# A perceiver block in float32: the subtraction that gives the low parts of the context rows, on VectorE instead of GpSimd

## What was changed

Both subtractions move from the end of GpSimd's step to the end of VectorE's. They keep their operands, the wait for the high part and the signal; VectorE is at index `s + 1`, so it waits for `s + 2`.

```diff
@@ gpsimd, step(s, r), last part
-                if 0 <= r + 1 < NP:
-                    i = s + 1
-                    gp.wait_ge(x_hi_ready, i + 1)
-                    both = x_hl[:, (r + 1) % RING]
-                    gp.tensor_tensor(both[:, :, A_LO], xh[:, (r + 1) % 2, :, 0:P], both[:, :, A_HI].bitcast(F32), ALU.subtract)
-                    gp.tensor_tensor(both[:, :, DC:DC + CX - 1], xh[:, (r + 1) % 2, :, P:ONE],
-                                     both[:, :, P:ONE].bitcast(F32), ALU.subtract).then_inc(x_split, 1)
@@ vector, step(s, r), after the statistics of the rows of r + 2
+                if 0 <= r + 1 < NP:
+                    dve.wait_ge(x_hi_ready, s + 2)
+                    both = x_hl[:, (r + 1) % RING]
+                    dve.tensor_tensor(both[:, :, A_LO], xh[:, (r + 1) % 2, :, 0:P], both[:, :, A_HI].bitcast(F32), ALU.subtract)
+                    dve.tensor_tensor(both[:, :, DC:DC + CX - 1], xh[:, (r + 1) % 2, :, P:ONE],
+                                      both[:, :, P:ONE].bitcast(F32), ALU.subtract).then_inc(x_split, 1)
```

## What the kernel has to compute

```python
xn = layernorm(ctx, ln_x_g, ln_x_b)                  # 12544 x 192
ln = layernorm(layernorm(x), ln_l_g, ln_l_b)         # 128 x 256
q  = rmsnorm(heads(ln @ Wq.T)) * 64**-0.5            # 4 heads of 64
k, v = heads(concat([xn @ Wkv.T, ln @ Wlkv.T]))      # k is rms-normed too
p  = softmax(where(mask, q @ k.T, -max))
x  = x + (p @ v) @ Wo.T + bo
x  = x + top1_experts(layernorm(x))                  # 8 experts, hidden 512
x  = x + top2_experts(layernorm(x))
```

## The kernel as it stood

| what | value |
|---|---|
| time, median of 3 runs | 397.76 us (396.96 to 397.76) |
| span of the profiled execution | 395.9 us |
| busy: PE, DVE, ACT, POOL | 372.8, 257.3, 292.8, 284.2 us |
| TensorE busy, granted clock, 20 to 40 us | 13.45 of 20 us, 0.61 |
| the two subtractions, L397 and L398, means | 0.69 us (150 to 250 us) and 0.89 us (whole run) |

### Profiler output for the unedited kernel

One profiled execution on the slowest core, in us unless ns is written; L12 is line 12 of the kernel. 1 busy time (PEld: TensorE's weight loads), 2 busy tenths in 40 slices (PEclk: granted clock), 3 DMA queues, 4 the chain that ended last, 5 costly groups with the idle time before them and its releaser, 6 DMA issues. The chain is left out here.

```text
span 395.9 us, 8666 instructions
## 1 busy us (share of the span) xinstructions
PE 372.8 (94%) x2572; PEld 339.2 (86%) x2572; DVE 257.3 (65%) x752; ACT 292.8 (74%) x553; POOL 284.2 (72%) x282
## 2 busy tenths in 40 slices
PE   7439999999999999999999999999999999997996
PEld 6138999999999999999999999999999788987996
DVE  5087877877787787777778777777875433335532
ACT  1046888898888889888888988888897725881784
POOL 2078788888888888888888888888886341675274
PEclk9957999999999999999999999999999999998999
DMA  7044433344433434544330110111000000000000
GB/s 260 0 147 147 122 103 99 117 146 146 143 121 78 119 122 146 146 133 138 86 100 20 40 40 25 35 40 40 2 1 2 0 2 2 0 3 0 2 2 13
DMA packets 21317, 28.55 MB, mean 72 GB/s; under 512 B 1443, under 2 KB 16692, under 8 KB 21300
## 3 DMA queue, kind: packets, MB, share of 16 engines
q1 hardware_dynamic: 20432, 27.73, 23.2%
q10 hardware_dynamic: 868, 0.61, 0.5%
HBM read 28.20 MB, written 0.13 MB: 72 GB/s over the span
## 5 line engine op out<-in xcount | busy, mean ns | idle before, releaser
L580 DVE TENSOR_TENSOR e_lo<-e_f,e_hi 128x512 fp32r<-128x512 f32 x98 | 68.2, 696 | 71.3 <-ACT e_hi L442 65.9
L385 POOL TENSOR_TENSOR k_rs<-k_ms,minus_half 128x8 f32<-128x8 f32 x49 | 80.9, 1650 | 33.5 <-DVE k_ms L617 33.5
L449 ACT ACTIVATE e_f<-bank,bias 128x512 f32<-128x512 f32 x98 | 66.8, 681 | 13.3 <-PE bank L834 12.7
L442 ACT ACTIVATE e_hi<-e_f 128x512 fp32r<-128x512 f32 x98 | 61.8, 630 | 1.6
L481 ACT ACTIVATE x_hl<-xh 128x382 fp32r<-128x382 f32 x49 | 25.7, 524 | 45.7 <-DVE xh L632 43.8
L389 POOL TENSOR_TENSOR kn<-k_sb,k_rs 128x512 f32<-128x512 f32 x49 | 51.2, 1046 | 6.5
L834 PE MATMUL bank<-q_hi,kT_hi 128*128 128x256 f32 x196 | 55.3, 282 | 0.3 <-DVE q_lo L610 0.3
L834 PE MATMUL bank<-q_lo,kT_hi 128*128 128x256 f32 x196 | 55.2, 282 | 0.0
L834 PE MATMUL bank<-q_hi,kT_lo 128*128 128x256 f32 x196 | 54.8, 280 | 0.2 <-DVE kT_lo L622 0.2
L849 PE MATMUL bank<-wk_hi,xT 128*128 128x256 f32 x196 | 52.2, 288 | 1.3 <-ACT xT L476 1.3
L849 PE MATMUL bank<-wk_lo,xT 128*128 128x256 f32 x196 | 51.8, 285 | 0.0
(11 more groups left out here) (177 smaller groups left out, 979.8 us busy)
## 6 DMA issues: line engine op xcount, KB each, us to landing
x_in<-in_ctx SPq DMA_DIRECT2D x49, 192.0 KB, 2.4
w<-in_L_attn_W SPq DMA_DIRECT2D x8, 1024.0 KB, 6.1
w<-in_L_ffn_W SPq DMA_DIRECT2D x8, 1024.0 KB, 6.2
w<-in_wkvT SPq DMA_DIRECT2D x1, 512.0 KB, 4.9
w<-in_wlkvT SPq DMA_DIRECT2D x1, 512.0 KB, 6.2
w<-in_wqT ACTq DMA_DIRECT2D x1, 256.0 KB, 5.1
woT<-in_woT ACTq DMA_DIRECT2D x1, 256.0 KB, 6.0
x_nat<-in_x SPq DMA_DIRECT2D x1, 128.0 KB, 2.4
```

The costliest lines, as they stand in the source:

```text
L385: gp.tensor_tensor(k_rs[:], k_ms[:], minus_half[:, 0:2 * H], ALU.pow).then_inc(k_rs_ready, 1)
L442: act.activation(e_hi[:, j], e_f32[:, j], ACT.Copy).then_inc(e_hi_ready, 1)
L449: act.activation(e_f32[:, j], S_BANK[j][:], ACT.Exp, bias=b).then_inc(probs_ready, 1)
L580: dve.tensor_tensor(e_lo[:, j], e_f32[:, j], e_hi[:, j].bitcast(F32), ALU.subtract).then_inc(e_split, 1)
```

## Expected

The prediction took TensorE to bound the kernel where the change acts. With the loop just fitting at 5.8 us a step and a start-up gain of 0.2 us, it forecast 397.5 us, range 396.4 to 401.8.

## On the chip

Slower: a run takes 0.63% more time than it did.

| | before | after |
|---|---|---|
| median of 20 runs each, us | 397.56 (395.95 to 399.1) | 400.57 (396.71 to 401.61) |
| ratio, 95% interval | | 1.0063 [1.0044, 1.0083] |
| span of the profiled execution, us | 395.9 | 397.3 |
| busy DVE, POOL, us | 257.3, 284.2 | 303.5, 220.6 |

The account below looks back on a forecast made before the run.

Parts of the forecast that it names:

- no change to speak of: Whole kernel: the time stays within 0.2% of the kernel before, chance 0.45.
- a loop that loses 0.1 us a step: Loop: if the ring takes 5.9 us, TensorE pays about 4.5 us after 0.5 us of slack; time 402.2 us.
- TensorE bounds the loop and is full at full clock.: Loop, 180 to 240 us: TensorE is busy all 60 us at clock 1.00, about 5.8 us a step.
- The two instructions leave GpSimd, and TensorE never waited for them in the loop.: Some 45 steps: two subtractions leave GpSimd; they were waited for only twice, both times in the start-up.
- VectorE and GpSimd exclude each other: Loop: the subtractions come due about 0.2 us after kn starts, wait until it ends near 184.0, finish near 184.5.
- The ring of e_lo: Loop: e_lo to k_rs 2.55 us, k_rs and kn 2.8, subtractions 0.55, less about 0.1 overlap: 5.8 us, barely fitting.
- In the start-up the sum is a gain of 0.2 us.: Start-up: the second row's split is no longer delayed, VectorE's weights come about 0.4 us later; net gain 0.2 us.
- the wait of 9.4 us for the first subtractions: Start-up, kernel before: 9.4 us of the wait for the subtractions stand before the first subtraction could begin.

## Afterwards

### Why the prediction was wrong

The measured time was slower by 0.63%, where no change to speak of was the likeliest case, though 400.57 us lies inside the range of 396.4 to 401.8 us: that the range holds it is luck, for its upper part stood for a loop that loses 0.1 us a step, which did not come. **The main cause lies in the start-up: TensorE reaches the first scores early, stands idle for 1.6 us waiting for q's low part, and in most executions its granted clock then falls from 1.00 to 0.50 under the scores; that is 1.5 of the 2.5 us.** With the move made in the start-up alone, the kernel took 399.63 us against 397.12 us. In that trace, from the first score product to the first product with exponentials, 5.40 us passed, 3.4 us of them at the half clock, against 4.21 us at full clock in the kernel before. In the changed kernel with TensorE also kept busy between the expert layers (by 16 more transposes whose result nobody reads), the same stretch took 5.72 us and the kernel 398.64 us; seven more such transposes in the gap ahead of the scores brought the stretch back to 4.22 us and the time to 397.35 us.

*"TensorE bounds the loop and is full at full clock."* Right: it is busy for 60 of 60 us from 180 to 240 us, before and after, at clock 1.00.

*"The two instructions leave GpSimd, and TensorE never waited for them in the loop."* Right: GpSimd lost 64 us of busy time and the loop gained nothing.

*"VectorE and GpSimd exclude each other, so the subtractions wait until kn (the scaled keys) is done."* The exclusion is there; the order holds only in every second step of the loop. The two start within 0.1 us of each other, and whoever gets in first holds the other up: the subtraction takes 1.23 us instead of 0.41 us, or kn 1.52 us instead of 1.04 us (19 of 49). Once a turn of four steps a late kn makes TensorE's step 0.05 us longer; that makes 0.5 us over the loop, which no term of the sum held. With the loop alone moved, the kernel lost 0.3% [0.08%, 0.52%], which includes this 0.5 us. The Trainium skill, "SBUF — State Buffer", section "Who interferes with whom", says that a VectorE instruction with two inputs in SBUF contends with a GpSimd instruction that reads SBUF. The trace agrees, in both directions, with these 1.23 and 1.52 us.

*"The ring of e_lo (the exponentials' low part), k_rs, kn and the subtractions takes 5.8 us and just fits; at 5.9 us it costs 4.5 us."* The ring is real and the estimate was close to its edge: with the subtractions forced to come after kn, a step took 5.94 us and the kernel 403.68 us. The changed kernel stays out of it with a step of 5.81 us (23.22 / 4). In its trace some subtractions run ahead of kn; that this is what lets the ring fit was not tried by itself.

*"In the start-up the sum is a gain of 0.2 us."* This is the step that failed. Its parts were seen rightly in kind: GpSimd's power for q no longer delays the second row's split, and the subtractions delay the weights. But a gain was booked where TensorE gets its rows sooner, without asking what it would wait for next, and the sum had no term for the clock. The first scores hang on q's low part, and this came later, not sooner. The first x_rstd on GpSimd, a subtraction on VectorE and the first score product, in the kernel after:

```profile
20.01 0.73 POOL L378 TENSOR_TENSOR x_rstd<-x_var,minus_half 128x2 f32<-128x2 f32 x1 [6.84 <-issue]
...
32.19 1.13 DVE L643 TENSOR_TENSOR x_hl<-xh,x_hl 128x126 fp32r<-128x126 f32 x1
...
35.91 0.39 PE L833 MATMUL bank<-q_hi,kT_hi 128*128 128x256 f32 x1 [1.59 <-DVE q_lo L603]
```

The first and the last of these in the kernel before:

```profile
20.30 0.73 POOL L378 TENSOR_TENSOR x_rstd<-x_var,minus_half 128x2 f32<-128x2 f32 x1 [6.96 <-issue]
...
35.98 0.39 PE L834 MATMUL bank<-q_hi,kT_hi 128*128 128x256 f32 x1 [0.35 <-DVE q_lo L610]
```

Counted from that x_rstd, the first scores start 15.9 us later with the move and 15.7 us without, so the order of the work alone costs 0.2 us. The exclusion has a hand in it: the second subtraction, of 0.28 us, took 1.13 us under the kn that began at 31.95 us, and from there to q's low part VectorE had no pause. All that TensorE did sooner turned into idle time, 0.4 us of waiting before and 1.6 us after, and the idle time into a lower clock. A reading was off too, without effect: of the wait of 9.4 us for the first subtractions, only 8.3 us stand before the first of them begins, at 22.43 us.

The sum as measured, for the pair with TensorE kept busy between the layers: 1.5 us for the clock (5.72 less 4.22 us), 0.3 us for the order, 0.5 to 0.6 us for the loop; together 2.3 to 2.4 us, against 2.55 us between the medians. The transposes ahead of the scores bear this out: with them the distance in that pair goes from 0.63% to 0.24%, or 0.95 us, where the order and the loop make 0.8 to 0.9 us.

The profile of the changed kernel by itself misleads here. In the execution that it shows, the clock was 1.00 from 32 us to the end of the attention, although TensorE had waited 1.59 us there too, and the stretch from the first scores on took 4.23 us; it lost 0.5 us up to the end of the attention and 0.9 us behind it, where the half clock between the expert layers lasted longer. In the runs of the kernel before, the mean granted clock varies too, from 0.970 to 0.978, and filling that stretch in both kernels left them 2.55 us apart. The mean granted clock of a whole run hides the loss as well (0.974 before and 0.973 after in the two profiles), for the changed kernel's clock also rises earlier: from 32 to 34 us it was 1.00, and 0.50 before. How often the clock falls under the scores was not counted by itself; in the changed kernel with TensorE kept busy between the layers the mean granted clock was below 0.980 in 10 of 12 runs, with the seven transposes added in 1 of 12.

### What to carry to other kernels

Before booking a gain for an engine that gets its input sooner, follow it to its next wait: if that wait doesn't move, the gain is idle time, and idle time on TensorE can cost more than it frees, when the work behind it then runs at half clock. Here, moving work from GpSimd to VectorE did not part the two, both of which have their operands in SBUF: look for the instructions that will start at the same time, and for what follows the one that loses. When one profile shows less than the runs do, compare the halves of the change and several traces before explaining the one at hand.

### What the runs showed of the hardware

The granted clock of TensorE fell from its upper level (2.4 GHz, 1.00) to its lower one (1.2 GHz, 0.50) after idle pieces of 0.5 and 1.6 us, with some 1.1 us of work between them, in the trace with the start-up alone moved; it stayed at the lower one for 3.4 us although TensorE was busy again, and under it the same products took 5.40 us instead of 4.2 us. With the last idle piece halved, to 0.84 us, it didn't fall. Nor did it in the profile of the changed kernel, with pieces of 0.95 and 1.59 us: the same program falls in one execution and not in another, and no run here shows what decides it. The Trainium skill, "TensorE: Matmul & The Clock Gate", section "Part 1: The HAM clock gate", describes the lower rate as the default that activity releases. The trace agrees: the clock went to 0.57 after the idle pieces and was back at 1.00, with TensorE busy for all of 40 to 42 us.

A kn of 1.04 us was stretched to 1.52 us by two VectorE subtractions of 0.41 and 0.28 us, the first of which began 0.01 us after kn's recorded start and kept its usual 0.41 us. So a long GpSimd record can be one that waits; that its record begins before it has its operands is a reading of these rows that nothing here tests.
